# A KAN layer's basis tiles made two slots at a time, with the mask of the next pair issued ahead

### What does this kernel compute?

```python
h = concatenate([patchify(x) @ W.T + b, txt], axis=1)          # (32, 273, 192)
h = h + attention(layernorm(h))
def kan_layer(x, w):                  # w: (Dout, Din, 16)
    basis = bspline_basis(x)          # (N, Din, 16), cubic, uniform knots in [-4, 4]
    return einsum('ndk,odk->no', basis, w)
h = h + kan_layer(kan_layer(layernorm(h), w1), w2)              # 192 -> 512 -> 192
```

### Which lines change?

Two neighbouring slots become one step of VectorE, with one mask instruction (1092 elements per partition) and one product (2184), by access patterns over two or four of the value tiles. There are three mask buffers, and a step issues the mask of the following pair ahead of its own product. A basis tile of the first layer is laid out by half, then high and low. The step waits for both of its basis buffers, and TensorE's first slot of a pair waits for the whole pair. The plan counts 1.8 us per pair where it counted 1.05 or 1.0 per slot, so that the order of the work on all engines is laid out anew.

```diff
+NPAIR = NSLOT // 2
+MASKS = 3
...
-                old = slot_before(n)
-                add("dve", i, ("slot", g, k), 1.05 if g == 0 else 1.0,
-                    ("pe", i, slot_of(old)) if old >= 0 else ("pe", i - 1, slot_of(old + NSLOT)), *ready)
+                made = ("dve", i, ("slot", g, k - k % 2))
+                if k % 2 == 0:
+                    old = slot_before(n + 1)
+                    add("dve", i, ("slot", g, k), 1.8,
+                        ("pe", i, slot_of(old)) if old >= 0 else ("pe", i - 1, slot_of(old + NSLOT)), *ready)
...
-        mask = sb("mask", [P, 2, GW], F16)
-        basis = sb("basis", [P, E_BUF, 2, GW], F16)
+        mask = sb("mask", [P, MASKS, 2 * GW], F16)
+        basis = sb("basis", [P, E_BUF, 2 * GW], F16)
...
-                        eng.wait_ge(s_basis, i * NSLOT + n + 1)
+                        eng.wait_ge(s_basis, i * NPAIR + n // 2 + 1)
...
+            def pair_of_slots(g, k):
+
+                if g:
+                    return 2, k % 4, 0, GW, IDX0 + k // 4
+                j = k // 2
+                return 4, 0, 0 if j < 4 else N, N, IDX0 + j if j < 4 else small[:, j - 4:j - 3]
+
+            def new_mask(i, g, k):
+
+                pair = i * NPAIR + (SLOT0[g] + k) // 2
+                wait(eng, s_basis, pair - MASKS + 1)
+                a, m, x0, w, scal = pair_of_slots(g, k)
+                ve.tensor_scalar(mask[:, pair % MASKS, :].rearrange("p (a n) -> p a n", a=a),
+                                 idx[:, g % 2, m:m + a, x0:x0 + w], scal, None, ALU.is_equal).then_inc(s_mask, 1)
...
                     if k == 0:
                         eng.wait_ge(s_ca, (i * 3 + g + 1) * N_CA)
+                        new_mask(i, g, k)
+                    if k + 2 < SLOTS[g]:
+                        new_mask(i, g, k + 2)
+                    if k == 0:
                         eng.wait_ge(s_cp, (i * 3 + g + 1) * N_CP)
...
-                    for to, at, m, scal in parts:
-                        op = ve.tensor_scalar(mk[:, to], idx[:, st, m, at], scal, None, ALU.is_equal)
-                    op.then_inc(s_mask, 1)
-                    eng.wait_ge(s_mask, i * NSLOT + n + 1)
-                    for to, at, m, _ in parts:
-                        v2 = val[:, st, m, :, at]
-                        op = ve.tensor_tensor(e[:, :, to], mk[:, to].unsqueeze(1).broadcast_to(list(v2.shape)), v2,
-                                              ALU.mult)
-                    op.then_inc(s_basis, 1)
+                    wait(eng, s_slot, i * NSLOT + slot_before(n + 1) + 1)
+                    pair = i * NPAIR + n // 2
+                    eng.wait_ge(s_mask, pair + 1)
+                    a, m, x0, w, _ = pair_of_slots(g, k)
+                    b = basis_buffer(n)
+                    v2 = val[:, g % 2, m:m + a, :, x0:x0 + w]
+                    e = basis[:, b:b + 2, :].rearrange("p s f -> p (s f)").rearrange("p (a l n) -> p a l n", a=a, l=2)
+                    mk = mask[:, pair % MASKS, :].rearrange("p (a n) -> p a n", a=a).unsqueeze(2)
+                    ve.tensor_tensor(e, mk.broadcast_to(list(v2.shape)), v2, ALU.mult).then_inc(s_basis, 1)
```

More of the change, by code:

```diff
@@ L261, in prep @@
             if o == "a8":
-                more = [("dve", i, ("slot", 0, SLOTS[0] - 1)) if g == 2 else ("dve", i - 1, ("slot", 2 - g, NCP - 1))]
+                more = [("dve", i, ("slot", 0, SLOTS[0] - 2)) if g == 2 else ("dve", i - 1, ("slot", 2 - g, NCP - 2))]
             if o == "a12" and g == 0 and i == 0:
@@ L281, in back @@
                         [("pool", i, ("prep", g, f"p{m}")) for m in range(4)] if k == 0 else []
-                old = slot_before(n)
-                add("dve", i, ("slot", g, k), 1.05 if g == 0 else 1.0,
-                    ("pe", i, slot_of(old)) if old >= 0 else ("pe", i - 1, slot_of(old + NSLOT)), *ready)
+                made = ("dve", i, ("slot", g, k - k % 2))
[3 more added lines that the diff above has]
+                        ("pe", i, slot_of(old)) if old >= 0 else ("pe", i - 1, slot_of(old + NSLOT)), *ready)
                 if g == 0:
-                    add("pe", i, ("first", k), 1.42, ("dve", i, ("slot", g, k)), ("act", i + 1, ("yT", NT - 1)),
+                    add("pe", i, ("first", k), 1.42, made, ("act", i + 1, ("yT", NT - 1)),
                         ("act", i - 1, ("hidden", HB - 1)), ("dve", 0, ("split", N_W1 - 1)))
@@ L289, in back @@
                 else:
-                    add("pe", i, ("slot", g, k), 1.18, ("dve", i, ("slot", g, k)), ("act", i, ("hidden", 1)),
+                    add("pe", i, ("slot", g, k), 1.18, made, ("act", i, ("hidden", 1)),
                         ("sp", i, ("w2", (n - SLOTS[0]) // PIECE)))
@@ L878, in back @@
                     n = step[-1]
-                    e = basis[:, basis_buffer(n), :, :]
+                    e = basis[:, basis_buffer(n), :].rearrange("p (h l n) -> p h l n", h=2, l=2)
                     if kind == "first":
@@ L889, in back @@
                     for half in (0, 1):
-                        hi, lo = (e[:, x, N * half:N * half + N] for x in range(2))
+                        hi, lo = (e[:, half, x, :] for x in range(2))
                         c = 2 * n + half
@@ L903, in back @@
                     piece = (n - SLOTS[0]) // PIECE
-                    eng.wait_ge(s_basis, i * NSLOT + n + 1)
+                    eng.wait_ge(s_basis, i * NPAIR + n // 2 + 1)
                     if n % PIECE == 0:
                         eng.wait_ge(s_w2[piece % RINGS], 16 * ((i + 2) * (NW2 // RINGS) + piece // RINGS + 1))
-                    e = basis[:, basis_buffer(n), :, :]
+                    e = basis[:, basis_buffer(n), :].rearrange("p (l n) -> p l n", l=2)
                     if g == 1 and k == 0:
@@ L1063, in back @@
                         if o == 8:
-                            wait(eng, s_basis, i * NSLOT + (0, -SLOTS[2], SLOTS[0])[g])
+                            wait(eng, s_basis, i * NPAIR + (0, -SLOTS[2], SLOTS[0])[g] // 2)
                         act(idx[:, g % 2, o - 8, :], x4, ACT.Copy, bias=IDX0 - 0.25 * (o - 8)).then_inc(s_ca, 1)
@@ L1244, in back @@
                     n = SLOT0[g] + k
-                    st = g % 2
                     if k == 0:
                         eng.wait_ge(s_ca, (i * 3 + g + 1) * N_CA)
+                        new_mask(i, g, k)
+                    if k + 2 < SLOTS[g]:
+                        new_mask(i, g, k + 2)
+                    if k == 0:
                         eng.wait_ge(s_cp, (i * 3 + g + 1) * N_CP)
-                    wait(eng, s_slot, i * NSLOT + slot_before(n) + 1)
-                    e = basis[:, basis_buffer(n), :, :]
@@ L1252, in back @@
[L1252 to L1266, removed]
```

### Where does the old version spend its time?

One profiled execution on the slowest core, in us unless ns is written; L12 is line 12 of the kernel. 1 busy time (PEld: TensorE's weight loads), 2 busy tenths in 40 slices (PEclk: granted clock), 3 DMA queues, 4 the chain that ended last, 5 costly groups with the idle time before them and its releaser, 6 DMA issues.

```text
span 4336.9 us, 86593 instructions
## 1 busy us (share of the span) xinstructions
PE 3949.7 (91%) x32320; PEld 3373.7 (78%) x32320; DVE 3495.9 (81%) x9116; ACT 2261.7 (52%) x4861; POOL 747.2 (17%) x872
## 2 busy tenths in 40 slices
PE   5399999999999999999999999999999999999998
PEld 5287777888877887777887777887777887777886
DVE  6488888887878887878887888888888888888887
ACT  2655545555545555545555545555545555545552
POOL 0011212111112111112111112111112111112111
PEclk7589999999989998989999999999999999999999
DMA  5311222211222211222211222211222211222212
GB/s 175 108 51 53 75 76 72 65 53 52 79 76 72 65 55 50 79 76 72 65 55 50 78 77 72 68 49 52 79 76 72 72 51 56 69 76 72 60 59 72
DMA packets 187296, 301.83 MB, mean 70 GB/s; under 512 B 20554, under 2 KB 114208, under 8 KB 186112
## 3 DMA queue, kind: packets, MB, share of 16 engines
q1 hardware_dynamic: 186880, 296.30, 23.1%
HBM read 269.80 MB, written 26.42 MB: 68 GB/s over the span
## 4 chain that ended last, share of the span: by engine, by line
PE 47%; DVE 26%; issue 7%; DMA 7%; ACT 6%; SPq 5%; POOL 2%; DVEq 0%; ACTq 0%
PE pf L919 21%; DVE basis L1273 8%; PE pf L897 8%; DVE corr L1169 5%; DVE probs L1157 4%; SPq L683 4%; PE po L834 4%; DVE mask L1268 3%; PE pt L819 3%; PE pf L750 3%; POOL val L1407 2%; DMA q_kept<-q_split 2%; DMA k_kept<-k_split 2%; ACT idx L1065 2%; PE ps L767 1%
## 5 line engine op out<-in xcount | busy, mean ns | idle before, releaser
L919 PE MATMUL pf<-basis,w_sb 128*128 128x273 f16 x10240 | 1380.7, 293 | 8.4 <-DVE basis L1273 8.4
L919 PEld LDWEIGHTS pf<-basis,w_sb 128*128 128x128 f16 x10240 | 1033.9, 102 | 260.1 <-DVE basis L1273 9.6
L897 PE MATMUL pf<-basis,w_sb 128*128 128x273 f16 x9216 | 1204.5, 282 | 2.8 <-DVE basis L1273 2.8
L1273 DVE TENSOR_TENSOR basis<-mask,val 128x1092 f16<-128x1092 f16 (+1 forms) x1792 | 1074.7, 618 | 48.5
L897 PEld LDWEIGHTS pf<-basis,w_sb 128*128 128x128 f16 x9216 | 905.7, 102 | 169.5 <-issue 3.0
L1407 POOL TENSOR_TENSOR val<-vtmp,val 128x546 f16<-128x546 f32 x384 | 472.4, 1253 | 1547.8 <-ACT val L1071 1546.5
L1028 ACT ACTIVATE pT_sb<-pt 91x384 f32<-91x384 f32 (+1 forms) x832 | 394.4, 474 | 486.2 <-PE pt L819 482.5
L834 PEld LDWEIGHTS po<-v,pT_sb 91*128 91x128 f32 x4608 | 612.1, 201 | 14.7 <-ACT pT_sb L1028 4.2
L1020 ACT ACTIVATE probs<-probs,nmax 128x273 f32<-128x273 f32 (+1 forms) x832 | 424.8, 518 | 380.1 <-DVE nmax L1157 374.3
L1268 DVE TENSOR_SCALAR mask<-idx 128x546 f16<-128x546 f16 (+1 forms) x1536 | 426.6, 292 | 224.0 <-PE pf L919 171.3
L834 PE MATMUL po<-v,pT_sb 91*128 91x17 f32 x4608 | 601.0, 257 | 2.7 <-ACT pT_sb L1028 2.0
(11 more groups left out here) (134 smaller groups left out, 3710.8 us busy)
## 6 DMA issues: line engine op xcount, KB each, us to landing
w_sb<-w_split SPq DMA_DIRECT2D x512, 384.0 KB, 3.1
x_sb<-xT SPq DMA_DIRECT2D x32, 588.0 KB, 3.8
q<-q_kept SPq DMA_DIRECT2D x256, 51.2 KB, 2.3
k<-k_kept SPq DMA_DIRECT2D x256, 51.2 KB, 2.3
w_sb<-w SPq DMA_DIRECT2D x32, 384.0 KB, 3.8
q_kept<-q_split SPq DMA_DIRECT2D x32, 204.8 KB, 2.8
k_kept<-k_split SPq DMA_DIRECT2D x32, 204.8 KB, 2.9
out<-hres SPq DMA_DIRECT2D x32, 204.8 KB
```

Source lines behind the costliest of these rows:

```text
L897: mm = nc.tensor.matmul(hidden_bank(i, b)[:, 0:N], w, x, start=(c == 0 and n_ == 0), stop=(c == 23 and n_ == 2))
L919: mm = nc.tensor.matmul(out_banks(i)[m][:, 0:N], w, x, start=first_mm, stop=last_mm)
L1273: op = ve.tensor_tensor(e[:, :, to], mk[:, to].unsqueeze(1).broadcast_to(list(v2.shape)), v2, ALU.mult)
```

### What were the times without the change?

| | |
|---|---|
| time, median of 3 | 4328.93 us |
| profiled execution | 4338.68 us, span 4336.9 us |
| TensorE matmuls busy | 3949.7 us (91%) |
| VectorE busy | 3495.9 us (81%) |
| ScalarE busy | 2261.7 us (52%) |
| GpSimd busy | 747.2 us (17%) |
| mean granted TensorE clock | 0.936 of full speed |
| basis products (L1273) | 1792 instructions, 1074.7 us |
| masks (L1268) | 1792 instructions (three shapes), 488.8 us |

### Faster or slower?

Run time stayed within half a per cent, down by 0.49%.

The change makes the kernel faster by half a per cent: 4308.01 us (median of 7 runs, 4302.27 to 4319.03) against 4328.93 us before (median of 7, 4322.53 to 4340.27), a ratio of 0.9951 with a 95% interval of 0.9932 to 0.9969. The forecast was 4284 us: right in its side, and about twice too large.

The account below looks back on a forecast made before the run. The prediction took TensorE, in its fixed order, as the bound; about half of its 73.3 and 11 us waits for VectorE plus a few us of clock made 45 us, so 4329 less 45 gave 4284 us, between 4205 and 4355.

Parts of the forecast that it names:

- TensorE bounds the kernel in a fixed order: Whole kernel: TensorE, in an order laid out ahead, sets the time, busy for 3949.7 of 4336.9 us.
- A pair costs VectorE 1.6 us: VectorE's tile step: mask of 1092 at 0.34 and product of 2184 at 1.25 us, against 1.95 to 2.5 us before.
- some 300 us of its work go away: VectorE over 512 and 192 pairs: about 300 us less work, most of it becoming waits for free basis buffers.
- The gain is about half of TensorE's waits for VectorE: TensorE's waits for the softmax step (73.3 us) and basis tiles (some 11 us): about half expected back.
- a few us of clock: TensorE's clock after gaps: a few us gained as the gaps become shorter.
- the sum: Whole kernel: half of the softmax and basis-tile waits plus a few us of clock, 45 us off 4329, about 4284 us.
- The wait for the k load: TensorE's largest idle part, 164.8 us: a round trip through DMA that the change was said not to touch.
- the sentence on the other side: Softmax steps behind a pair on VectorE come later, their wait doubling with the new order: about 4390 us; slower 0.26.
- The way to the other side: A pair holds VectorE 1.6 us, needs two free buffers; softmax wait doubles with the new order: about 4390 us; slower 0.26.

### Why was the prediction right or wrong?

The main cause of the small gain: the change has two effects that nearly cancel, cheaper tiles and a worse order of the work. The cheaper tiles are worth 1.4 to 1.8% of the time (63 to 80 us); the new order, which the plan lays out because it counts a pair as one step of 1.8 us, takes back 1.0 to 1.35% (42 to 58 us). With the new order alone, and the old mask and product per slot, the kernel took 1.0135 times the time of before (1.0104 to 1.0165); with the old order kept, and one mask per pair and one product per slot, 0.9855 times (0.9813 to 0.9897); the change, which has both, 0.9951 times (0.9932 to 0.9969). TensorE's idle time shows it too: 387.2 us before, 450.2 us with the new order alone, 344.1 us with the cheaper tiles alone, 389.6 us with both.

- **TensorE bounds the kernel in a fixed order: right.** Whatever was changed, a sample needs 115 to 116 us of TensorE's work at full speed; the rest of its 127 to 132 us is idle time and the time at the lower clock.
- **A pair costs VectorE 1.6 us, and some 300 us of its work go away: right.** A second-layer pair takes 1.56 us from mask to mask, 0.35 and 1.21, and VectorE's busy time fell by 276 us. A product over two or four value tiles in one instruction kept the rate per element: 1.21 us for 2184 elements, where one of 1092 took 0.64 us.
- **The gain is about half of TensorE's waits for VectorE (73.3 us for the softmax step, 11 us for basis tiles) and a few us of clock, 45 us in all: this step failed.** Those two waits went from 73.3 and 11.2 us to 62.3 and 11.8 us, 10 us together where some 42 were counted. A third wait for VectorE, 18.4 us for the attention's output, was left out of the sum and fell to 1.6 us. The wait for the k load, counted as untouched, grew from 183.5 to 206.0 us, with the part for which the profile shows no cause. In total TensorE's idle time stayed (387.2 us before, 389.6 after).
- **The waits that were counted are also not where VectorE's time is felt.** With the masks left out in the old order, 436 us less of VectorE's work, the kernel took 0.9837 times the time of before, some 70 us less, while the wait for the softmax step hardly moved (73.3 to 71.6 us). Of TensorE's idle time 37 us went, 16.8 of them in the wait for the attention's output and 14.3 in the wait for k. The k round trip isn't untouched by VectorE, since it starts with a step there: from the last matmul for q and k to the end of that step a sample took 1.84 us before and 1.27 us without the masks. The rest of the gain is time at the lower clock, which also differs between executions of one kernel, so that its part isn't shown.
- **The order of the work had no term in the sum, only in the sentence on the other side: this is the term that was missed.** It costs 42 us with the cheaper tiles and 58 us with the old ones. The tiles gave 63 to 80 us, more than the 45 forecast. That the time still came out below 4329 us is the difference of two numbers of which the sum had neither; the right side was in part luck.
- **The way to the other side, a pair that holds VectorE in one piece and doubles the wait for the softmax step, to 4390 us: the size came out, the mechanism did not.** The new order with old tiles took 4402.32 us, but its wait for the softmax step was 62.3 us, less than before; it waited for k (220.7 us) and for the attention's output on VectorE (20.0 and 15.7 us). And pair steps that the plan counts as 2.1 and 2.0 us, with the old tiles, took 1.0022 times the time of before (0.9994 to 1.0049): holding VectorE for two slots did no harm in that order. It is the order laid out for 1.8 us that is bad, with either kind of tiles.

With the new tiles too, a count of 2.1 and 2.0 us gave 0.9878 times, 0.7% better than the count of 1.8, although a pair really takes 1.56 us. One difference between the orders can be read from the traces. Between the last matmul for q and k and the lookup matmul that waits for the loaded k, TensorE has 84 matmuls to do in the order for 1.8 us, 86 in the old one and 110 in the order for 2.0 us (means per sample), and it then sits idle for 5.9 us in the changed kernel, 5.2 us before and 1.0 us with the count of 2.0. The last of these waits for second-layer weights instead (138.2 us in all), so this is not the whole account; which of the plan's choices makes the difference stays open.

### What carries over to other kernels?

Where a plan turns estimated durations into the order of every engine, a change of an instruction is two changes, and each is to be timed alone: keep the old order with the new instructions, and the new order with the old instructions. A nearer estimate does not have to give a better order, so try a few counts and let the chip choose. And look beyond the longest wait that a profile puts down to an engine: its late results can also surface in shorter waits, and in waits for a DMA that starts behind them, as the k load did here.

### What was not expected of the hardware?

GpSimd's small instructions became slower without being touched. The groups of before, and then of the changed kernel (busy us, mean ns | idle before):

```profile
L1374 POOL TENSOR_TENSOR rstd<-rstd,small 91x3 f32<-91x3 f32 x64 | 67.3, 1052 | 5.3
L1395 POOL COPY z<-z 91x64 f32<-91x64 f32 x96 | 47.3, 510 | 108.2 <-DVE z L1130 107.0
```

```profile
L1378 POOL TENSOR_TENSOR rstd<-rstd,small 91x3 f32<-91x3 f32 x64 | 165.7, 2589 | 5.3
L1399 POOL COPY z<-z 91x64 f32<-91x64 f32 x96 | 136.6, 1460 | 23.8 <-DVE z L1134 23.8
```

GpSimd's busy time rose from 747.2 to 981.3 us. The new order alone doesn't do it: with the old tiles it was 746.1 us, and with the old order and cheaper tiles 929.7 us. But the order has a part: with the change's own tiles and the pairs counted as 2.1 and 2.0 us it was 834.4 us, and the copy of z took 459 ns. VectorE's waits for GpSimd's rstd rose from 18.2 to 54.8 us. VectorE was held in its instructions as well: while GpSimd was working, one mask took 1.26 us and the product behind it 2.24 us, where undisturbed ones take 0.43 and 1.28:

```profile
2097.51 1.26 DVE L1211 TENSOR_SCALAR mask<-idx 128x1092 f16<-128x1092 f16 x1
2098.69 2.24 DVE L1279 TENSOR_TENSOR basis<-mask,val 128x2184 f16<-128x2184 f16 x1
```

The Trainium skill says of this, in "SBUF — State Buffer", section "SBUF: two separate sides", that VectorE and GpSimd share a pair of ports as an exclusive lock: a GpSimd instruction, or a VectorE one in a 2-port mode or (against a GpSimd read) with two inputs in SBUF, holds it for the whole instruction, with the other engine blocked meanwhile. The stretched instructions of both engines (a mask of 1.26 us for 0.43, GpSimd's 2589 ns for 1052) fit this; that it is a lock, and not a slower sharing, no run here shows. What it costs in the end was not measured by itself.

The spread of one kernel's runs was also wider than expected: on one chip 13 runs of the kernel before took 4306.22 to 4344.57 us, and the quicker ones had a higher mean clock (0.943 at the fastest, 0.934 at the slowest), so that differences below half a per cent need many runs.
